# A ternary feed-forward block ahead of a state-space mixer: quantizing two weight tiles at a time, and the order around it

### What does this kernel compute?

```python
xn = _layernorm(x)                      # x: 4 x 256 x 512
def _bitlinear(x, w):
    scale = mean(abs(w))
    q = round(clip(w / (scale + 1e-5), -1, 1))   # -1, 0 or 1
    return x @ (q * scale).T
gate = _bitlinear(xn, w_gate)           # w_gate, w_up: 1376 x 512
up = _bitlinear(xn, w_up)
ffn = _bitlinear(gate * up, w_down)     # w_down: 512 x 1376
dt = clip(softplus(xn @ dt_w.T + dt_bias), 0, 100)   # for the mixer
x = x + mixer(xn, dt, ...) + ffn
```

### Which lines change?

Gate and up weights are quantized two tiles at a time and in turn (gate pair, then up pair), with `d_u` and `d_l` as scratch; each piece now stands behind the step's product and low part in VectorE's order and not ahead of them. The total of the down weights stands behind step 5 (step 1 before), the sums of ScalarE that feed it in steps 0 to 3. GpSimd quantizes four tiles of the down weights and VectorE seven, in steps 9 to 11. The dt steps 0 and 1 move from steps 8 and 9 into `down(0)`, and those behind them one token tile later. At the start VectorE sums one piece of the up weights where it summed two, ScalarE three where it did two; the dt projection is in parts, and the first two gate tiles go ahead of the first up tile.

```diff
--- before.py
+++ after.py
-        POOL_TILES = 8
+        POOL_TILES = 4
...
-                    pe.wait_ge(s_asum, (4, 6, 10)[m])
+                    pe.wait_ge(s_asum, (4, 7, 11)[m])
                     if m == 1:
-                        pe.wait_ge(s_asum_up, 2)
+                        pe.wait_ge(s_asum_up, 1)
...
-                def project_dt(n):
-                    pe.wait_ge(s_dtlo, 1)
-                    pe.wait_ge(s_xlo, 4 * (n + 1))
-                    for w, v in ((w_hi, xn_hi), (w_hi, xn_lo), (w_lo, xn_hi)):
+                def project_dt(n, part):
+                    if part == 0:
+                        pe.wait_ge(s_dthi, 1)
+                        pe.wait_ge(s_xhi, 4 * (n + 1))
+                    if part == 1:
+                        pe.wait_ge(s_dtlo, 1)
+                    if part == 2:
+                        pe.wait_ge(s_xlo, 4 * (n + 1))
+                    w, v = ((w_hi, xn_hi), (w_lo, xn_hi), (w_hi, xn_lo))[part]
...
+                def gate_or_up(e, up):
+                    n, i, m = e // IT, e % IT, rows(e)
+                    q, bank, done = (qu, 4, s_up) if up else (qg, 2, s_gp)
+                    if e >= 2:
+                        pe.wait_ge(s_prod, e - 1)
+                    if n == 0:
+                        pe.wait_ge(s_q, quantized(e, up))
...
-                project_dt(0)
+                project_dt(0, 0)
+                project_dt(0, 1)
                 total(0)
-                project_dt(1)
+                project_dt(0, 2)
+                for part in range(3):
+                    project_dt(1, part)
+                gate_or_up(0, False)
                 total(1)
-                for e in range(EV):
...
-                    if e == 1:
+                gate_or_up(1, False)
+                gate_or_up(0, True)
+                gate_or_up(1, True)
+                for e in range(2, EV):
+                    gate_or_up(e, False)
+                    gate_or_up(e, True)
+                    if e == 5:
                         total(2)
...
+                root(0)
+                high_part(0)
+                high_part(1)
...
+                root(1)
+                sum_piece(0, 0)
+                high_part(2)
+                sum_piece(0, 1)
+                high_part(3)
+                high_part(4)
+                sum_piece(0, 2)
+                high_part(5)
+                high_part(6)
+                high_part(7)
+                sum_piece(0, 3)
+                for c in range(3):
                     sum_piece(1, c)
-                for c in range(4):
-                    sum_down(c)
...
+                    if e == 12:
+                        act.wait_ge(s_ddve, 1)
+                        act.activation(d_l[:, :], d_u[:, :], ACT.Ln).then_inc(s_dact, 1)
...
-                        if u == 0:
-                            act.wait_ge(s_asum, 10)
+                        if u in (0, 3, 6, 9):
+                            act.wait_ge(s_asum, 8 + u // 3)
...
+                    if e < 4:
+                        sum_down(e)
...
-                    if e == 9:
-                        act.wait_ge(s_ddve, 1)
-                        act.activation(d_l[:, :], d_u[:, :], ACT.Ln).then_inc(s_dact, 1)
...
-                def ternary(i, ms=(0, 1)):
+                def ternary(m, lo, hi, before, done):
+
+                    cols = slice(lo * P, min(hi * P, I))
+                    width = min(hi * P, I) - lo * P
+                    less = (d_u, d_l)[m][:, 0:KC * width].rearrange("p (k f) -> p k f", k=KC)
+                    raw, q = ((raw_g, qg), (raw_u, qu))[m]
+                    if before:
+                        dve.wait_ge(s_q, before)
+                    dve.tensor_scalar(less, raw[:, :, cols], nthr[:, m:m + 1], None,
+                                      ALU.is_lt).then_inc(s_below, 1)
+                    dve.wait_ge(s_below, done)
+                    dve.scalar_tensor_tensor(out=q[:, :, cols], in0=raw[:, :, cols], scalar=thr[:, m:m + 1],
+                                             in1=less, op0=ALU.is_gt, op1=ALU.subtract).then_inc(s_q, hi - lo)
...
-                STEPS = {0: (2, 3), 1: (4, 5, 6, 7), 2: (8,), 3: (9,)}
-
-                for c in (0, 1):
-                    dve.wait_ge(s_w[1][c], 16)
-                    dve.tensor_reduce(asum[:, 1, c:c + 1], raw_u[:, c, :], mybir.AxisListType.X, ALU.add,
-                                      apply_absolute_value=True).then_inc(s_asum_up, 1)
+                def down_ternary(i):
+
+                    dve.wait_ge(s_thr, 9)
...
+                STEPS = {0: (0, 1), 1: (2, 3), 2: (4, 5, 6, 7), 3: (8, 9)}
+                DOWN_TERNARY = {9: (4, 5), 10: (6, 7), 11: (8, 9, 10)}
+
                 threshold(0)
-                ternary(0, (0,))
+                ternary(0, 0, 1, 0, 1)
+                dve.wait_ge(s_w[1][3], 16)
+                dve.tensor_reduce(asum[:, 1, 3:4], raw_u[:, 3, :], mybir.AxisListType.X, ALU.add,
+                                  apply_absolute_value=True).then_inc(s_asum_up, 1)
+                ternary(0, 1, 2, 1, 2)
                 threshold(1)
-                ternary(0, (1,))
-                ternary(1)
+                ternary(1, 0, 1, 0, 3)
+                ternary(1, 1, 2, 3, 4)
                 for e in range(EV + 1):
-                    if e + 2 < IT:
-                        ternary(e + 2)
+                    if e == 0:
+                        ternary(0, 2, 4, 2, 5)
                     if e < EV:
...
+                    up = e % 2 == 0
+                    lo = e + 2 if up else e + 3
+                    if lo < IT:
+                        ternary(1 if up else 0, lo, min(lo + 2, IT), 2 * lo - (0 if up else 2),
+                                lo + (4 if up else 3))
+                    if e >= 1:
+                        for i in DOWN_TERNARY.get(e, ()):
+                            down_ternary(i)
                         if u % IT == IT - 1:
...
-                    if e == 1:
+                    if e == 5:
                         threshold(2)
-                    if e in (8, 9):
-                        dt_step(e - 8)
```

More of the change, by code:

```diff
@@ L371, in total @@
                     mm.then_inc(s_tot, 1)
-                def project_dt(n):
-                    pe.wait_ge(s_dtlo, 1)
-                    pe.wait_ge(s_xlo, 4 * (n + 1))
-                    for w, v in ((w_hi, xn_hi), (w_hi, xn_lo), (w_lo, xn_hi)):
[L377 to L381, removed]
+                def project_dt(n, part):
[7 more added lines that the diff above has]
+                    w, v = ((w_hi, xn_hi), (w_lo, xn_hi), (w_hi, xn_lo))[part]
+                    for k in range(KC):
+                        mm = pe.matmul(ps[:, n, :], w[:, 1, k, :], v[:, k, n * HT:(n + 1) * HT],
+                                       start=(part == 0 and k == 0), stop=(part == 2 and k == KC - 1))
+                    if part == 2:
+                        mm.then_inc(s_dproj, 1)
@@ new lines, in quantized @@
+                def quantized(e, up):
+                    if e < 2:
+                        return e + (3 if up else 1)
+                    first, pair = e - e % 2, min(2, IT - (e - e % 2))
+                    return 2 * first + (2 if up else 1) * pair
+                def gate_or_up(e, up):
[5 more added lines that the diff above has]
+                        pe.wait_ge(s_q, quantized(e, up))
+                    for k in range(KC):
+                        for v in (xn_hi, xn_lo):
+                            mm = pe.matmul(ps[0:m, bank + e % 2, :], q[:, k, i * P:i * P + m],
+                                           v[:, k, n * HT:(n + 1) * HT],
+                                           start=(k == 0 and v is xn_hi), stop=(k == KC - 1 and v is xn_lo))
+                    mm.then_inc(done, 1)
@@ L461, in sum_down, with root, high_part @@
                     if c == 0:
-                        act.wait_ge(s_asum, 6)
+                        act.wait_ge(s_asum, 7)
                     act.activation(in_lo[:, lo:hi, :], raw_d[:, lo:hi, :], ACT.Abs,
                                    accum_out=asum[:, 2, c:c + 1]).then_inc(s_asum, 1)
-                for h in range(2):
+                def root(h):
                     act.wait_ge(s_stat, 10 * h + 9)
                     act.activation(std[:, 4 * h:4 * h + 4], std[:, 4 * h:4 * h + 4], ACT.Sqrt).then_inc(s_std, 1)
+                def high_part(t):
+                    act.wait_ge(s_xt, t + 1)
+                    act.activation(xn_hi[:, :, t * P:(t + 1) * P],
+                                   ps[:, 2 + t % 4, :].rearrange("p (k t) -> p k t", k=KC),
+                                   ACT.Copy).then_inc(s_xhi, 1)
+                root(0)
+                high_part(0)
+                high_part(1)
                 act.wait_ge(s_dt, 16)
@@ L640, in dt_step @@
                     op.then_inc(s_ddve, 1)
-                STEPS = {0: (2, 3), 1: (4, 5, 6, 7), 2: (8,), 3: (9,)}
-                for c in (0, 1):
-                    dve.wait_ge(s_w[1][c], 16)
```

(27 more changed lines are left out.)

### What did one profiled run look like?

The page is one execution under the profiler, slowest core; times in us unless marked ns, Lnnn a source line. Parts: engine busy times, 40 slices in busy tenths (PEclk is TensorE's granted clock), DMA queues, the critical chain, the costliest instruction groups (busy, mean ns, idle before and its releaser), DMA issues.

```text
span 1619.2 us, 24905 instructions
## 1 busy us (share of the span) xinstructions
PE 1588.4 (98%) x8436; PEld 1260.1 (78%) x8436; DVE 1220.0 (75%) x1777; ACT 1169.8 (72%) x2876; POOL 1061.9 (66%) x686
## 2 busy tenths in 40 slices
PE   6999999999999999999999999999999999999997
PEld 5678777787777877787777877787777877787776
DVE  7962667776878688777878687777877688777876
ACT  5412598858887588848887688858887688858883
POOL 1900278856877478756877577756876577756875
PEclk9999999999999999999999999999999999999999
DMA  7000232222222323222322233222322222223221
GB/s 281 1 27 33 83 111 93 92 77 60 92 92 79 103 92 93 91 70 64 109 90 80 82 105 99 75 68 95 108 92 78 71 93 92 79 77 99 92 79 66
DMA packets 67759, 140.20 MB, mean 87 GB/s; under 512 B 5456, under 2 KB 7504, under 8 KB 67632
## 3 DMA queue, kind: packets, MB, share of 16 engines
q1 hardware_dynamic: 67632, 138.61, 26.5%
HBM read 134.65 MB, written 3.93 MB: 86 GB/s over the span
## 4 chain that ended last, share of the span: by engine, by line
PE 84%; ACT 2%; DVE 1%; POOL 1%; issue 1%; DMA 0%; DVEq 0%; ACTq 0%
PE ps L862 47%; PE ps L931 7%; PE ps L929 7%; PE ps L930 7%; PE ps L878 7%; PE ps L896 4%; PE ps L882 3%; PE ps L906 1%; ACT dec L1016 1%; PE ps L938 1%; PE ps L907 0%; POOL dec L1259 0%; DMA c_row<-decays 0%; ACT dec L1026 0%; ACT dec L1022 0%
## 5 line engine op out<-in xcount | busy, mean ns | idle before, releaser
L1259 POOL TENSOR_TENSOR dec<-dec,cb 128x768 f32<-128x768 f32 x256 | 490.3, 1916 | 246.8 <-ACT dec L1026 246.3
L1094 DVE SCALAR_TENSOR_TENSOR cv<-ps,par,cv 128x510 f32<-128x510 f32 (+2 forms) x456 | 340.1, 746 | 208.8 <-ACT cv L1000 198.0
L862 PE MATMUL ps<-xn_hi,w_hi 128*128 128x512 f32 x1152 | 329.0, 407 | 2.2 <-PEq L289 1.1
L1016 ACT ACTIVATE dec<-c_row,tok_g 128x128 f32<-128x128 f32 x1024 | 325.2, 392 | 1.7 <-issue 1.4
L862 PE MATMUL ps<-xn_lo,w_hi 128*128 128x512 f32 x1152 | 316.3, 396 | 0.0
L862 PE MATMUL ps<-xn_hi,w_lo 128*128 128x512 f32 x1152 | 316.3, 396 | 0.0
L862 PEld LDWEIGHTS ps<-xn_hi,w_lo 128*128 128x128 f32 x1152 | 217.2, 189 | 53.1
L862 PEld LDWEIGHTS ps<-xn_lo,w_hi 128*128 128x128 f32 x1152 | 216.6, 188 | 52.5
L862 PEld LDWEIGHTS ps<-xn_hi,w_hi 128*128 128x128 f32 x1152 | 204.7, 189 | 40.1 <-POOL w_lo L1249 1.6
L1249 POOL TENSOR_TENSOR w_lo<-w_raw,w_hi 128x512 fp32r<-128x512 f32 x143 | 200.1, 1400 | 27.9 <-ACT w_hi L973 27.9
L1268 POOL TENSOR_TENSOR g_lo<-zs,g_hi 128x512 fp32r<-128x512 f32 x96 | 132.1, 1377 | 130.3 <-ACT g_hi L1037 130.3
(11 more groups left out here) (146 smaller groups left out, 2491.2 us busy)
## 6 DMA issues: line engine op xcount, KB each, us to landing
c_row<-decays SPq DMA_DIRECT2D x128, 512.0 KB, 4.7
w_raw<-w_in SPq DMA_DIRECT2D x146, 260.0 KB, 2.8
wo_raw<-w_out SPq DMA_DIRECT2D x32, 513.0 KB, 3.7
raw_g<-w_gate SPq DMA_DIRECT2D x4, 688.0 KB, 10.8
raw_u<-w_up SPq DMA_DIRECT2D x4, 688.0 KB, 14.7
raw_d<-w_down SPq DMA_DIRECT2D x3, 768.0 KB, 18.2
acc<-x SPq DMA_DIRECT2D x4, 512.0 KB, 5.6
out<-acc SPq DMA_DIRECT2D x8, 256.0 KB, 2.0
```

The lines of the kernel that those rows point to most:

```text
L862: mm = pe.matmul(ps[:, t % 3, :], w[:, tile % 2, k, :], v[:, k, n * HT:(n + 1) * HT], start=(w is w_hi and v is xn_hi and k == 0), stop=(w ...
L1016: down = act.activation(dec[:, d, 2 * b + e, 2 * z, :], c_row[:, u % 2, e, c:c + P], ACT.Relu, bias=c_g[:, t, h:h + 1], scale=-1.0)
L1094: tap = dve.scalar_tensor_tensor(out=cur, in0=taps_view(ps[:, t % 3, :], 0, S - d), scalar=par[:, tile, 3 - d:4 - d], in1=cur, op0=ALU.mul ...
L1259: pool.tensor_tensor(v, v, cb[:, 2 * n + b, :, :].rearrange("p c l -> p (c l)") .unsqueeze(1).to_broadcast([P, 2, 3 * P]), ALU.mult).then_ ...
```

### How fast was the old version?

| | before |
|---|---|
| median of the runs | 1622.02 us |
| the profiled execution's own time | 1620.97 us |
| its span | 1619.2 us |
| TensorE busy, share of the span | 1588.4 us, 98% |
| VectorE, ScalarE, GpSimd busy | 1220.0, 1169.8, 1061.9 us |
| granted clock, mean | 0.997 |
| stage 60 to 80 us: TensorE, VectorE, ScalarE, GpSimd busy | 17.63, 17.86, 9.66, 19.00 us |
| stage 120 to 140 us: the same | 20.00, 6.75, 7.35, 0.00 us |

### Faster or slower?

New time over old: 0.9976, so close to no change.

The changed kernel takes 1616.4 us (median of seven executions, 1615.80 to 1619.69) beside 1621.2 us for the kernel before; the ratio is 0.9976 with a 95% interval of 0.9965 to 0.9987. Timed again on another occasion it took 1616.4 us beside 1620.7 us, ratio 0.9972 (0.9962 to 0.9982).

The account below looks back on a forecast made before the run. The prediction took VectorE, late beside GpSimd in steps 5 to 10, to bound the prologue's first half. Its terms, -8.5 + 2 + 1.5 + 1 - 0.5 = -4.5 us, gave 1617.5 us, between 1613.0 and 1621.5 us.

Parts of the forecast that it names:

- Why VectorE was late: Prologue steps 5 to 10: VectorE shares the stretch with GpSimd, a comparison taking 1.52 us instead of 0.48 us.
- Moving the product ahead of the quantizing: VectorE's order in the prologue steps: named as part of the change that removes TensorE's 6.0 us of waits, without separate size.
- What was to be gained, 8.5 us: Prologue: nearly all of 6.0 us waiting for VectorE's product and 2.5 us for the first down sum goes, at most.
- the clock with 0.5 us: Between 80 and 100 us: the clock of 0.91 may return to 1.00, worth at most 1.8 us, counted as 0.5.
- The start, 2 us to give back: Step 2 has to wait for a gate pair VectorE quantizes before the product of step 0, costing about 2 us.
- The down tiles, 1.5 us: Steps 9 to 12: seven down tiles on VectorE, partly beside GpSimd's four, cost about 1.5 us.
- The reciprocal, 2.5 us gained and 1 us lost: Behind the first down sum: its 2.5 us wait goes; second sum and step 12's product are delayed, about 1 us.
- The strongest way to the other side: Fourteen VectorE operations each lose about 1 us, TensorE stands some 10 us, ending at 1623.0 us; slower by over 0.2%: 0.10.

### Why was the prediction right, and where its steps missed?

The forecast was 1617.5 us, 4.5 us faster; the kernel took 1616.4 us beside 1621.2 us, and the two timings give ratios of 0.9976 and 0.9972, a gain of 3.9 and 4.5 us. The main cause is the one that the forecast named: TensorE no longer waits for VectorE's product in steps 5 to 10. Steps 2 to 12 took 46.3 us before and take 42.2 us now, although the down total (0.8 us) moved in among them: 4.9 us saved. Two traces of the changed kernel are spoken of below, a first of 1617.9 us and a second of 1614.7 us; the trace before spans 1619.2 us.

**Why VectorE was late.** The forecast said that it shares the stretch with GpSimd, and took the removal of the overlap for the cause. That part is shown: with the total of the down weights behind step 5 and four down tiles on GpSimd, seven on VectorE, and nothing else changed in the kernel before (single tiles and old order kept), the waits fell from 6.0 to 0.2 us and the kernel took 1618.4 us beside 1620.6 us. But the forecast gave the two tiles at a time no share, and they have one of their own: with the early total and eight tiles on GpSimd put back into the changed kernel the steps waited only 1.4 us (and the first down product 4.0 us for GpSimd's eighth tile, 1619.2 us in all), and with single tiles under that overlap the waits rose to 6.9 us and the time to 1621.9 us. Beside GpSimd two tiles as four short operations took VectorE 3.8 us, as two long ones 2.5 us; without GpSimd 2.4 and 2.1 us. So either of the two parts removes most of the waits in the steps, and the gains of the two do not add. Moving the product ahead of the quantizing, which the forecast named among the helpers, was in the last of these kernels too, and the waits stayed: they were then for the quantized up tiles, 4.9 us by the matmuls, and not for the product.

The Trainium skill, page "GPSIMD Engine Reference", section "Key points", says that GpSimd shares its SBUF interfaces with VectorE, with contention for VectorE instructions in a two-port mode or with two SBUF inputs. The traces agree for two inputs: the quantizing operation went from 0.75 to 1.67 us. The comparison has one input and went from 0.48 to 1.52 us. No view names its mode; that 512 more columns cost it 0.27 us, and the quantizing operation 0.54 us (without GpSimd), fits a two-port mode.

**What was to be gained, 8.5 us.** The 6.0 us of waits were read from the weight loads; by start times they cost 5.2 us (46.3 us less eleven steps of 3.73 us). The wait for the first down sum cost 2.3 us, and the eight matmuls behind it at half pace another 1.6 us, together 9.1 us. The forecast counted the clock with 0.5 us: mis-sized by 1.1 us although the granted clock of 0.91 over 20 us was before it, worth 1.8 us by its own working. That the clock would stay at 1.00 was not certain: in three of the kernels tried afterwards it fell behind waits of 2.8 to 4.0 us.

**The start, 2 us to give back.** The forecast had step 2 wait for a gate pair that VectorE quantizes ahead of the product of step 0. The mechanism was right, the size was not: step 2 waits for the product behind the gate pair 0.5 us and for its up pair 0.4 us, 0.9 us in all. The first trace seemed to confirm 2 us (step 2 starts 2.0 us later than before), but in the main for other reasons: its dt projection began 1.1 us later than before and ran matmuls at half pace. These came and went between executions: the traces with the overlap put back and with the dt steps put back have the same start as the changed kernel and none of them, and the kernel before with only the total and the split changed has the old start and some seven of them.

**The down tiles, 1.5 us.** The forecast charged this for seven down tiles on VectorE, partly beside GpSimd. Right in kind, too small: three waits make the first down product 2.2 us longer up to its first sum (7.25 us from its first matmul to that of the next token tile, 5.0 us before). Each such operation lost up to 1.0 us beside GpSimd (1.51 us for a comparison, 0.48 us alone), the last two of them beside GpSimd's work on the mixer's weights and not beside its down tiles.

**The reciprocal, 2.5 us gained and 1 us lost.** The forecast put it behind the first down sum. The wait for the first sum went away, and 0.5 us (for the second sum) and 0.7 us (for the product of step 12) came in its place, read from weight loads. Where the total and the split alone were changed and the reciprocal stayed ahead of the first sum, that wait was 3.0 us. With the dt steps put back ahead of the down sums in the changed kernel, the time was 1620.9 us, 4.5 us more. The forecast would have said that the wait for the first sum returns. It did not show: the two small dt steps, and a wait of 1.0 us for ScalarE that came with them, delayed the last down tiles, the waits for these grew from 2.7 to 5.4 us, and the clock fell behind them; fourteen matmuls at half pace (2.8 us) brought TensorE to the sum just when it was done, so what the reciprocal itself would have cost is hidden. That run put back the small steps and the large one together, so their shares are open.

**The sum.** In the second trace of the changed kernel the mixer starts 4.4 us earlier: 1.4 us net from the first down product (24.0 to 22.7 us), 4.1 us from steps 2 to 12, less 0.5 us at the start and 0.6 us in step 13 and behind. The mixer lasts as long as before (1455.9 and 1456.0 us), as forecast. The net of 4.5 us was forecast closely because its errors cancel, and that is luck: the clock gave 1.1 us more and the start cost 1.1 us less than counted, while the waits for the product were worth 0.8 us less (5.2 us), the wait for the first sum 0.2 us less, and the down tiles cost 0.7 us more. Another 0.6 us went to the late and slow dt projection of this trace, which the forecast did not have: its step 2 starts at 36.26 us, and at 35.61 us in the trace with the same start and no slow matmuls.

**The strongest way to the other side** was that each of the fourteen operations on down tiles loses about 1 us to GpSimd, and the kernel ends at 1623.0 us. That figure comes out as 1622.0 - 8.5 - 0.5 + 10 us, from the median that the kernel before had shown by then; with the 2 and 1 us for the start and the reciprocal, which the forecast itself counted, it would be 1626.0 us. Four of the fourteen lost 0.9 to 1.1 us (1.51 to 1.67 us where 0.48 and 0.75 us are usual), the first eight 4.9 us together. But GpSimd was done at 81 us, ahead of the last three tiles (from 82.9 us on), which ran at full pace.

### What carries over to other kernels?

When two engines slow each other, first keep them apart, then make the operations of the one that matters fewer and longer; here each alone removed most of the waits in the steps, and the second brought nothing to them once the first was done (41.8 us for steps 2 to 12 with single tiles, 42.2 us with two at a time). What is pushed out of one stage comes due where its consumer starts: both ways of placing the down tiles ended in a wait in the first down product. A wait of TensorE is worth more than its length if the clock falls behind it; look at the granted clock in a narrow stage right behind each wait.

### What did the runs show of the hardware?

**The clock behind a wait.** Waits of TensorE's weight loads, and the granted clock of the stages behind: 2.5 us, down to 0.74 (95 to 100 us, kernel before); 2.8 us, in the steps, 0.75 (60 to 66 us, single tiles under the overlap); 3.3 us and two of 0.9 us, 0.64 and 0.68 (dt steps put back); 4.0 us, 0.66 (overlap put back); but 3.0 us, 8 us after three of 0.6 to 0.9 us, 1.00 (the kernel before with only the total and the split changed); three of 0.9 us alone, 1.00 (changed kernel). So a wait of the same size can cost the clock or not. In the kernel before, the slow ones looked like this (timeline of TensorE):

```profile
94.39 0.80 PE L398 MATMUL ps<-qd,in_hi 128*128 128x512 f32 x1 [2.11 <-DVE acc L688]
...
95.41 0.63 PE L398 MATMUL ps<-qd,in_hi 128*128 128x512 f32 x1
95.84 0.63 PE L398 MATMUL ps<-qd,in_lo 128*128 128x512 f32 x1
...
98.51 0.39 PE L398 MATMUL ps<-qd,in_lo 128*128 128x512 f32 x1
98.74 0.40 PE L398 MATMUL ps<-qd,in_hi 128*128 128x512 f32 x1
```

They start 0.43 us apart, and 0.23 us apart later: 1.2 GHz and 2.4 GHz. The Trainium skill, page "TensorE: Matmul & The Clock Gate", section "Wait — 56ns, not 53.3ns?" of Part 1, gives 426.7 ns for 512 columns at the lower level, which agrees, and 215.7 ns at the upper, where these traces show 0.23 us; for this kernel the measured value holds.

**Half pace without a lower clock in the record.** In the first trace of the changed kernel the first matmuls of the dt projection took about 0.63 us as well (seven of the eight from 21.11 to 24.50 us), while the granted clock of that stage reads 1.00:

```profile
21.11 2.06 PE L383 MATMUL ps<-xn_hi,w_hi 128*128 128x512 f32 x4
22.97 1.69 PE L383 MATMUL ps<-xn_hi,w_lo 128*128 128x512 f32 x4
```

```profile
21.10:24.50 3.40, 3.40 (x11) 2.69 (x10) 1.35 (x2) 3.00 (x4) 0.00 (x0) 1.00 1.02 396
```

At the start of a kernel the matmuls' own durations say more than that column. In the second trace about four matmuls were so. What decides in which executions this happens was not tried.

**The reciprocal.** On 128x1024 elements it takes 6.54 us, where the other operations of the dt chain on the same elements take 0.69 to 1.23 us.
